# GpSimd's first scan inputs under the softplus, a value buffer of its own for the last chunk, attention's root ahead of the keys, and row copies ahead of the gate's SiLU, in a one-core decoder layer

## The edit

At the end of stage A: chunk 0's arrays and the first two rows of B are loaded earlier; GpSimd no longer waits for all stores, but for the projections, the convolution and its store; the last chunk's softplus argument gets a buffer, so that it is computed ahead of the delta of the chunk before; the carry's memset and the diagonal matrices come from VectorE right after the last delta; VectorE waits for all stores only after four scans; ScalarE no longer waits for the diagonals. In attention: `rstd` and `shift` are computed ahead of the key and value blocks, the values come first, then the keys of sequence 0, a few memsets, and the keys of the others; TensorE waits for keys only at each sequence's first scores. In the shared expert: ScalarE copies turned rows ahead of the SiLU of the same step.

```diff
@@ stage A, SyncE
+                if isinstance(i, int) and i == CHUNKS - 1:
+                    sp.wait_ge(a_xc_ok, CHUNKS * DG)
+                    for n in range(2):
+                        wait_from_one(sp, c_bb_ok, n * 16)
+                        load_b(0, n, n)
                 if in_range(i - 1, CHUNKS):
                     store(i - 1, st_delta, a_delta_ok, i, d_delta, a_delta)
-                if isinstance(i, int) and i == CHUNKS - 1:
+                if isinstance(i, int) and i == CHUNKS - 3:
                     for view, src in ((c_delta, d_delta), (c_xc, d_xc), (c_sz, d_sz)):
                         sp.dma_start(view[:, 0, :], src[0]).then_inc(c_ld, 16)
@@ scan stage, SyncE
-                    wait_apart(sp, c_dbx_ok, (c * NB + g + 1) * BGRP, ld_x[0], 2 * 16)
-                    wait_from_one(sp, c_bb_ok, (c * NB + g) * 16)
-                    load_b(c, g * BGRP, g % 2)
+                    if g >= 2 or not first_chunk(c):
+                        wait_apart(sp, c_dbx_ok, (c * NB + g - 1) * BGRP, ld_x[0], 2 * 16)
+                        wait_from_one(sp, c_bb_ok, (c * NB + g) * 16)
+                        load_b(c, g * BGRP, g % 2)
@@ GpSimd
-            all_stored(pool)
-            nc.gpsimd.memset(c_carry, 0.0).then_inc(c_dbx_ok, 2 * BGRP)
+            pool.wait_ge(a_xz_ok, CHUNKS * 8)
+            pool.wait_ge(a_xc_ok, CHUNKS * DG)
+            pool.wait_ge(a_sp_ok, CHUNKS)
+            pool.wait_ge(st_xc, CHUNKS * 16)
@@ ScalarE
-            act.wait_ge(c_set, 1)
...
+                s, half = shared_turn_at(i)
+                if s is not None:
+                    d_turned(s, half)
                 s, g = shared_at(i)
                 if s is not None:
                     d_gate(s, g)
-                s, half = shared_turn_at(i)
-                if s is not None:
-                    d_turned(s, half)
@@ TensorE
-            pe.wait_ge(x_kv_ok, 1)
+            pe.wait_ge(x_kT_ok, KD)
...
             def x_score(j):
+                if j % (SEQ // P) == 0:
+                    pe.wait_ge(x_kv_ok, j // (SEQ // P) + 1)
@@ VectorE, stage A
             def a_value(c):
                 dve.wait_ge(a_dr_ok, c + 1)
-                wait_from_one(dve, a_delta_ok, c)
+                if not is_last(c):
+                    wait_from_one(dve, a_delta_ok, c)
                 for g in range(DG):
-                    ins = ts(a_v[:, g * CHUNK:(g + 1) * CHUNK], psum[:, 7, :], ...
+                    ins = ts(v_of(c)[:, g * CHUNK:(g + 1) * CHUNK], psum[:, 7, :], ...
...
+                if is_last(i):
+                    a_value(i)
                 if in_range(i - 1, CHUNKS):
                     a_delta_step(i - 1)
                 if in_range(i, CHUNKS):
-                    a_value(i)
+                    if not is_last(i):
+                        a_value(i)
                     a_size(i)
             a_norm(0)
+            dve.wait_ge(setup, 1)
+            ts(flat(a_neg[:, :, :]), flat(a_neg[:, :, :]), -1.0, None, ALU.mult).then_inc(c_scan_ok, DG)
             rotation(dve, a_turn, *A_TURNS)
-            all_stored(dve)
-            dve.wait_ge(setup, 1)
-            v.link(ts(flat(a_neg[:, :, :]), flat(a_neg[:, :, :]), -1.0, None, ALU.mult))
+            dve.wait_ge(a_delta_ok, CHUNKS)
+            v.link(nc.vector.memset(c_carry, 0.0))
             for g in range(DG):
                 ins = ts(c_diag[:, g, :], s_ident[:, :], d_par[:, g:g + 1], None, ALU.mult)
-                if g == 0:
-                    ins.then_inc(c_scan_ok, DG)
             ins.then_inc(c_set, 1)
+            dve.wait_ge(a_sp_ok, CHUNKS)
+            dve.wait_ge(st_xc, CHUNKS * 16)
+            dve.wait_ge(st_sz, CHUNKS * 16)
...
                     scan(c, n, g)
+                    if slot == 3 and first_chunk(c):
+                        all_stored(dve)
@@ VectorE, attention
-            dve.wait_ge(x_kT_ok, KD)
+            roots(3)
+            stt(shift[:, :], mean[:, :], -1.0, rstd[:, :], ALU.mult, ALU.mult).then_inc(shift_ok, 1)
+            def x_keys(b):
+                for k in range(KD):
+                    ins = tt(x_kb[:, b, k], ...)
+                ins.then_inc(x_kv_ok, 1)
             for b in range(BATCH):
-                for k in range(KD):
-                    tt(x_kb[:, b, k], ...)
                 dve.wait_ge(x_v_ps, b + 1)
                 ... # the value block of sequence b
-            ins.then_inc(x_kv_ok, 1)
-            roots(3)
-            stt(shift[:, :], mean[:, :], -1.0, rstd[:, :], ALU.mult, ALU.mult).then_inc(shift_ok, 1)
+            dve.wait_ge(x_kT_ok, KD)
+            x_keys(0)
...
+            for b in range(1, BATCH):
+                x_keys(b)
```

More of the change, by code:

```diff
@@ L197, in decoder_layer @@
         a_tail = ar.take(2, DG, TAPS - 1)
+        a_v_last = ar.take(DG * CHUNK)
         a_words = ar.at
@@ L494, in a_stores @@
                     store(i + 1, st_xc, a_xc_ok, (i + 2) * DG, d_xc, a_xc[:, (i + 1) % 2, :])
+                if isinstance(i, int) and i == CHUNKS - 1:
[3 more added lines that the diff above has]
+                        load_b(0, n, n)
                 if in_range(i - 1, CHUNKS):
                     store(i - 1, st_delta, a_delta_ok, i, d_delta, a_delta)
-                if isinstance(i, int) and i == CHUNKS - 1:
+                if isinstance(i, int) and i == CHUNKS - 3:
                     for view, src in ((c_delta, d_delta), (c_xc, d_xc), (c_sz, d_sz)):
                         sp.dma_start(view[:, 0, :], src[0]).then_inc(c_ld, 16)
-            rotation(sp, a_stores, *A_TURNS)
-            all_stored(sp)
             C_ARRAYS = ((c_delta, d_delta), (c_xc, d_xc), (c_sz, d_sz))
@@ L514, in load_b @@
                 sp.dma_start(flat(c_bb[:, slot]), rows).then_inc(c_bb_ok, 16)
+            rotation(sp, a_stores, *A_TURNS)
+            all_stored(sp)
             NB = STATE // BGRP
@@ L1424, in a_taps, with is_last, v_of @@
                         ins.then_inc(a_tap_ok, 1)
+            def is_last(c):
+                return isinstance(c, int) and c == CHUNKS - 1
+            def v_of(c):
+                return a_v_last if is_last(c) else a_v
             def a_value(c):
                 dve.wait_ge(a_dr_ok, c + 1)
-                wait_from_one(dve, a_delta_ok, c)
+                if not is_last(c):
+                    wait_from_one(dve, a_delta_ok, c)
                 for g in range(DG):
-                    ins = ts(a_v[:, g * CHUNK:(g + 1) * CHUNK], psum[:, 7, :], w_dt[:, g:g + 1], b_dt[:, g:g + 1],
+                    ins = ts(v_of(c)[:, g * CHUNK:(g + 1) * CHUNK], psum[:, 7, :], w_dt[:, g:g + 1], b_dt[:, g:g + 1],
                              ALU.mult, ALU.add)
@@ L1437, in a_size @@
                 dve.wait_ge(a_v_ok, c + 1)
-                stt(a_av, a_v, -1.0, a_v, ALU.mult, ALU.max).then_inc(a_av_ok, 1)
+                if is_last(c):
+                    dve.wait_ge(a_ex_ok, c)
+                stt(a_av, v_of(c), -1.0, v_of(c), ALU.mult, ALU.max).then_inc(a_av_ok, 1)
             def a_delta_step(c):
@@ L1443, in a_delta_step @@
                 wait_from_one(dve, st_delta, c * 16)
-                stt(a_delta, a_v, 0.0, a_lp, ALU.max, ALU.add).then_inc(a_delta_ok, 1)
+                stt(a_delta, v_of(c), 0.0, a_lp, ALU.max, ALU.add).then_inc(a_delta_ok, 1)
             def a_turn(i):
@@ L1485, in scan @@
                     wait_from_one(dve, c_carry_ok, c * STATE + (n - STATE + 1))
-                    dve.wait_ge(c_dbx_ok, c * STATE + (n + 1 + 2 * BGRP))
+                    dve.wait_ge(c_dbx_ok, c * STATE + (n + 1))
                 dve.wait_ge(c_da_ok, c * (STATE * DG) + (n * DG + g + 1))
@@ L1572, in _ @@
             nc.vector.memset(x_vb[KEYS:P, :, :, 2 * HD + 1], 1.0)
-            dve.wait_ge(x_kT_ok, KD)
+            roots(3)
+            stt(shift[:, :], mean[:, :], -1.0, rstd[:, :], ALU.mult, ALU.mult).then_inc(shift_ok, 1)
+            def x_keys(b):
+                for k in range(KD):
+                    ins = tt(x_kb[:, b, k], x_kT[:, k, b, :].rearrange("p (o t) -> p o t", o=1).to_broadcast([P, HPT, KEYS]),
+                             x_mask.rearrange("p (h o) -> p h o", o=1).to_broadcast([P, HPT, KEYS]), ALU.mult)
+                ins.then_inc(x_kv_ok, 1)
             for b in range(BATCH):
-                for k in range(KD):
-                    tt(x_kb[:, b, k], x_kT[:, k, b, :].rearrange("p (o t) -> p o t", o=1).to_broadcast([P, HPT, KEYS]),
-                       x_mask.rearrange("p (h o) -> p h o", o=1).to_broadcast([P, HPT, KEYS]), ALU.mult)
                 dve.wait_ge(x_v_ps, b + 1)
```

## The computation

```python
xn = layernorm(x)                       # A: projections and inputs of the scan
xi, z = split(xn @ W_in)                # 512 channels each
xc = silu(causal_conv4(xi) + conv_b)
delta = softplus((xc @ W_dt) * w_dt + b_dt); B, C = xc @ W_x      # 16 states
h[t] = exp(delta*A) * h[t-1] + delta*B*xc                         # C: the scan
x += ((h @ C + D*xc) * silu(z)) @ W_out
x += attention(layernorm(x), ctx)       # X: 16 heads of 16, 64 keys a sequence
xf = layernorm(x)                       # top 8 of 64 experts a token
x += silu(xf@sh_gate) * (xf@sh_up) @ sh_down                      # D: shared expert
x += sum_k w_k * (silu(xf@gate_e) * (xf@up_e)) @ down_e           # E: routed experts
```

## Where the time went without the edit

| what | value |
| --- | --- |
| median of 3 runs | 2197.52 us (2188.93 to 2197.63) |
| the profiled execution's own time, its span | 2195.67 us, 2193.8 us |
| mean granted TensorE clock of the span | 0.931 of full |
| share of the span busy: PE, DVE, ACT, POOL | 85%, 77%, 54%, 56% |
| stage A, scan stage, attention, shared expert, experts, last sum: begin at about | 0, 236.5, 1034.7, 1310, 1526, 2075 us |
| last chunk's softplus: exp from, ln until, delta until, its store landed | 215.12, 220.34, 222.66, 226.7 us |
| ScalarE's third root ends; first scores matmul of attention starts | 1026.64 us, 1039.38 us |
| last row scatter of GpSimd issued, last shared sum ends, first expert rows loaded from | 1519.7, 1525.1, 1526.36 us |

### Its profile

How to read it: one execution, slowest core, us unless ns; L and a number is a source line. 1 busy time by engine, 2 the same in 40 slices (tenths; PEclk the granted TensorE clock), 3 DMA queues, 4 the chain that set the end, 5 groups by cost and what they waited for, 6 DMA issues and landing times.

```text
span 2193.8 us, 39167 instructions
## 1 busy us (share of the span) xinstructions
PE 1862.0 (85%) x9016; PEld 1278.5 (58%) x9016; DVE 1681.2 (77%) x3756; ACT 1190.9 (54%) x2140; POOL 1225.1 (56%) x905
## 2 busy tenths in 40 slices
PE   6994589898989899897998988898999999999600
PEld 2331346565555556565777765565888888888500
DVE  5887899998999899996579875444666666666588
ACT  3577587786777777774668664331333333333200
POOL 0000798887879787782105777765555555555400
PEclk9997799999999999999999889999999999999855
DMA  3335413122131312224993235224777668566587
GB/s 129 138 130 205 135 50 104 61 86 97 47 99 49 97 44 102 71 75 136 340 339 115 99 108 180 99 87 143 238 201 220 200 205 238 161 164 165 172 335 272
DMA packets 176861, 325.63 MB, mean 148 GB/s; under 512 B 22690, under 2 KB 130212, under 8 KB 165668
## 3 DMA queue, kind: packets, MB, share of 16 engines
q1 hardware_dynamic: 97476, 168.14, 24.0%
q10 hardware_dynamic: 51552, 78.65, 12.5%
q0 software_dynamic: 27648, 76.58, 9.4%
HBM read 173.61 MB, written 149.69 MB: 147 GB/s over the span
## 4 chain that ended last, share of the span: by engine, by line
PE 59%; DVE 19%; issue 8%; ACT 7%; DMA 4%; DVEq 1%; ACTq 1%; POOL 0%; SPq 0%; POOLq 0%
PE psum L1332 13%; DVE arena L1488 8%; PE psum L1343 6%; PE psum L1084 6%; PE psum L1051 5%; PE psum L1268 4%; PE psum L1323 3%; DMA arena<-d_outs 3%; PE psum L992 3%; PE psum L1281 2%; PE psum L995 2%; DVE arena L1505 2%; ACT arena L757 2%; PE psum L1100 2%; PE psum L1186 2%
## 5 line engine op out<-in xcount | busy, mean ns | idle before, releaser
L1488 DVE TENSOR_TENSOR_SCAN arena<-psum,arena 128x512 f32<-128x512 f32 x512 | 622.1, 1267 | 35.9 <-ACT psum L784 28.9
L629 POOL TENSOR_TENSOR arena<-arena 128x2048 f32<-128x2048 f32 x128 | 580.5, 4535 | 0.1
L667 POOL DMA_INDIRECT d_outs<-arena x320 | 306.8, 959 | 240.0 <-DVE arena L1830 130.7
L784 ACT ACTIVATE psum<-arena,a_neg 128x512 f32 (+1 forms) x512 | 350.5, 689 | 127.4 <-DVE arena L1488 123.8
L1051 PEld LDWEIGHTS psum<-s_ident,arena 128*128 128x128 f32 x2048 | 243.5, 145 | 301.3 <-ACT arena L757 113.3
L1084 PE MATMUL psum<-arena,s_ident 128*128 128x512 f32 x768 | 406.2, 612 | 0.0
L1051 PE MATMUL psum<-s_ident,arena 128*128 128x128 f32 x2048 | 312.7, 284 | 70.3 <-ACT arena L757 52.9
L1332 PE MATMUL psum<-arena 128*128 x1280 | 331.8, 382 | 0.8 <-DMA arena<-in_experts 0.8
L660 POOL DMA_INDIRECT d_rows<-arena,s_ct x256 | 249.9, 976 | 93.0 <-issue 76.1
L757 ACT ACTIVATE arena<-psum,s_ct 128x512 f32<-128x512 f32 x384 | 259.3, 676 | 47.3 <-PE psum L1051 35.1
L1822 DVE TENSOR_TENSOR arena<-arena,psum 128x128 f32<-128x128 f32 x320 | 92.2, 288 | 182.4 <-ACT arena L928 182.4
(11 more groups left out here) (208 smaller groups left out, 2802.4 us busy)
## 6 DMA issues: line engine op xcount, KB each, us to landing
d_rows<-arena SPq DMA_DIRECT2D x40, 1056.0 KB, 12.1
arena<-d_rows ACTq DMA_DIRECT2D x320, 132.0 KB
arena<-d_bc SPq DMA_DIRECT2D x128, 256.0 KB, 3.2
arena<-d_outs ACTq DMA_DIRECT2D x32, 1024.0 KB, 7.1
arena<-in_experts SPq DMA_DIRECT2D x128, 192.0 KB
arena<-d_delta SPq DMA_DIRECT2D x9, 1024.0 KB, 4.9
arena<-d_xc SPq DMA_DIRECT2D x9, 1024.0 KB, 8.0
arena<-d_sz SPq DMA_DIRECT2D x9, 1024.0 KB, 6.8
```

The lines of the kernel that those rows point to most:

```text
L629: nc.gpsimd.tensor_tensor(c_dbx[:, n % 2, :].rearrange("p (g t) -> p g t", g=DG), c_u[:, c % 2, :].rearrange("p (g t) -> p g t", g=DG), b, ...
L667: pool.indirect_dma_start(d_outs, bass.IndirectOffsetOnAxis(ap=e_idx[b], axis=0), e_o[b], None).then_inc(e_st[b], 16)
L784: nc.scalar.activation(psum[:, DA + g % DA_BANKS, :], c_delta[:, c % 2, g * CHUNK:(g + 1) * CHUNK], ACT.Exp, scale=a_neg[:, g, n:n + 1]).t ...
L1488: nc.vector.tensor_tensor_scan(c_h[:, n % HSLOTS, g, :], psum[:, DA + g % DA_BANKS, :], c_dbx[:, n % 2, g * CHUNK:(g + 1) * CHUNK], c_carr ...
```

## Timing with the edit

Change in run time: -0.68%.

With the change the kernel took 2177.65 us (median of 6 runs, 2176.39 to 2180.51) against 2195.57 us for the kernel before in the same series (2188.93 to 2197.63). The ratio is 0.9932, 95% interval 0.9916 to 0.9947: 15 us less, interval 12 to 18; the two medians stand 17.9 us apart. The profiled execution took 2176.39 us, the shortest of the six, its span is 2174.6 us against 2193.8, and the granted clock of the span is 0.937 against 0.931.

The account below looks back on a forecast made before the run. At three places everybody was taken to wait for one chain, so savings there reach the end: 9 (stage A's end) + 7 (attention) + 4 (shared expert) = 20 us less, likeliest 2177 us, range 2166 to 2188.

Parts of the forecast that it names:

- The sum: Over the whole kernel: 9 + 7 + 4 = 20 us less, or 26 us without the hold-up.
- the hold-up: Last delta and size steps each wait behind a whole GpSimd product, giving back some 6 us; chance 2 in 3.
- The end of stage A: Seam before the first scan: worth about 9 us, 14 without the hold-up; first scan near 220.5 instead of 236.5 us.
- The four diagonal multiplications: Before the first scan: 4.86 us beside GpSimd's four products, read as held up by GpSimd; about 0.7 us expected.
- the 200 to 214 us of the forecast: End of stage A: when GpSimd's products were expected to run, beside the last delta and size steps.
- So the softplus ends 3 us earlier: End of stage A: the last chunk's value step, 2.96 us, moves into an idle gap of 5.88 us.
- The third row of B: End of stage A: loaded only after all stores, which costs 1 to 2 us.
- ScalarE's wait for the shift: Attention: ScalarE idles 8.09 us for the shift; without the keys ahead of it, 7.4 us of that go.
- each later stage simply starts when the one chain in front of it ends: At all three changed places: everybody waits for one chain, so time taken off it should reach the kernel's end.
- TensorE's waits for copies: Shared expert: 5.0 us of waits for copies behind a SiLU; counted as 4 us, scatters ending some 3 us before the stage.
- The way to the other side: GpSimd's products hold VectorE up throughout the softplus, clock worse in attention and shared expert: 2203 us; slower given 0.03.

## Looking back

### Why the prediction was right, and which terms were off

**The sum.** Forecast were 2177 us (2166 to 2188) and 20 us less; measured were 2177.65 us and 15 us less by the ratio (12 to 18), 17.9 by the medians. That the forecast time was met within 1 us is luck: 2177 was 20 us below a median of three runs, 2197.52 us, the kernel before took 2195.57 us in six, and the 15 us were made up of one term that came out 2 us larger and two that came out smaller by 6.5 us together. Its terms without the hold-up, 14, 7 and 4 us, also add up to 25 us and not 26. The main cause of the gain is the end of stage A: with that part alone the kernel took 0.9950 of the time before, 11 us less, of 15. The parts alone won 11 us (stage A, 7 to 15), 3 us (attention, 1 to 5) and 1.5 us (the swap of copy and SiLU, 5 us less to 1 more); that is about 15.5 together, which fits the 15 within these intervals.

**The end of stage A: "about 9 us, 14 without the hold-up".** Right in mechanism, slightly low: the first scan started 10.8 us earlier, and 15.5 us earlier in a kernel in which GpSimd's products were kept away from VectorE's last steps of the softplus. The wait for the last store (4.0 us), `u` (4.9 us) and the first product (4.5 us) no longer stand between the softplus and the first scan, 13.9 us there became 1.1. The four diagonal multiplications fell from 4.86 to 0.88 us once GpSimd was quiet, as argued from their ending together with its four products.

VectorE's part in a chunk's softplus is three steps: the value step makes the argument from PSUM, the size step takes its absolute value for ScalarE's exp, and the delta step adds the positive part of the argument to the result of ScalarE's ln.

**The hold-up: if both the delta and the size step wait behind a whole product, some 6 us are given back, "2 in 3".** It happened to one of the two steps. The size step, 2.29 us before, took 6.58; the delta step ahead of it took 2.58 and made the product wait. GpSimd also worked later than the 200 to 214 us of the forecast: `u` started at 203.5 us, when the store of xc had landed, and the second product ended at 221.4. With the two products moved to where VectorE runs no operation with two SBUF inputs, the size step took 2.28 us and the first scan started 4.7 us earlier than in the whole change, so the 4.3 us are the product's. The Trainium skill, page "SBUF — State Buffer", section "Who interferes with whom", says that a VectorE instruction with two SBUF inputs contends with a GpSimd instruction that reads SBUF, over a port pair that both share and that is "an exclusive lock". With that the traces agree, 6.58 us beside a running product and 2.28 without. The value step, whose one tensor input is in PSUM, took 2.96 us both beside GpSimd's work on `u` and without it.

**"So the softplus ends 3 us earlier".** It ended 2.0 us later: the value step did move into the gap, but the hold-up cost 4.3 us, and the last row copy of ScalarE came 0.6 us later.

**The third row of B, loaded only after all stores, 1 to 2 us.** Right at that place: the third state's scans start 11.5 us after the first scan (237.24 and 225.72), where it was 10.0 (246.54 and 236.54). The scan stage lasted as long as before in all (first to last scan 767.6 against 767.8 us), so in these two traces it did not reach the stage's end.

**Attention: ScalarE's wait for the shift, "7.4 us of that go".** In the traces the seam, from the last scan to attention's first rows, shrank by 7.3 us in each kernel that had this part. But with it alone the whole kernel won only 3 us (ratio 0.9986, 0.9975 to 0.9997). The prediction let the seam pass to the end undiminished; the step that failed is that each later stage simply starts when the one chain in front of it ends: counted at 7 us, this term was worth 3 (1 to 5). The shared expert has a second chain, GpSimd's row scatters. They begin behind a fill of the expert rows with zeros, which starts when the scan stage is over and not when attention begins: with the attention part alone the fill began at the same time as before (1026.8 and 1026.9 us), GpSimd waited 27.6 us for it instead of 17.3, and the first scatter came 1.9 us earlier and not 7.

**The shared expert: TensorE's waits for copies are 5.0 us, the scatters end only some 3 us before the stage, "so I count 4 us".** This term was mis-sized, and for the reason that stood in the same sentence. TensorE's waits for the copies (5.0 us) did vanish, but with the swap alone the kernel won 1.5 us, not distinguishable from nothing (0.9979 to 1.0006). In the trace of the whole change the shared expert even took 3.7 us more, 213.9 against 210.2: attention had gained on the scatters, the three buffers from which they read were full, and ScalarE and VectorE waited up to 7.3 us for scatters to land, and TensorE 12.9 us for ScalarE. The test is a pair of kernels that leave out half of the row scatters, one with the whole change and one with the stage A part alone: there the attention and shared expert parts together were worth 12.8 us by the medians (9 in the traces), with all scatters 4 us by the ratios. The prediction saw that the scatters ended "only some 3 us before" and took it for a cap of its own term; it was a cap on the attention term too.

**The way to the other side** (VectorE held up at every step of the softplus, and a worse clock in attention and the shared expert) did not come as a whole: there was one hold-up of 4.3 us, and the granted clock was lower in the shared expert only, 0.95 against 0.97; in attention it was 0.94 against 0.92, over the span 0.937 against 0.931.

Left open: how much the swap alone is worth between 5 us less and 1 us more, how the 12.8 us of the pair divide between attention and the swap, and whether the zero-fill or the scatters' own pace sets where they end; an earlier zero-fill was not tried.

### What to carry to other kernels

At a seam where one stage waits for "everything stored", list what the next stage's first instruction truly needs: here 12.8 of the 13.9 us between the last softplus and the first scan were a wait and products that did not depend on that softplus, and what the seam won, 10.8 us, reached the end (11 us for this part alone), because everything behind it shifted alike. Behind a seam with a second chain beside it, measure the slack of that chain before adding the gains up: the slack, here 3 us, bounds the sum of all terms behind the seam, not only the last one. Of 7.3 and 5.0 us, 4 reached the end. And work moved under another engine's idle time is only free where the two do not read SBUF in turns.

### What the runs showed of the hardware

- Issue order decides who waits: the delta step, 0.5 us ahead of the product, took 2.58 us and the product waited (the same step took 2.53 us with no product near it, so it lost nothing to it); the size step right behind it waited 4.3 us for the product; the second product must then have waited for the size step, since the two products took 12.95 us together, 4.5 us each when run apart.
- Four 128x128 multiplications of VectorE with one SBUF tensor input took 4.86 us beside four GpSimd products and 0.88 us without them. So an operation with one such input can be held up as well, while the value step, whose tensor input is in PSUM, took 2.96 us in either case.
- An indirect scatter of 128 rows of about 1 KB kept GpSimd busy for 0.96 us, the next one started 0.30 us later, and it landed 2.4 us after its issue (median of 256); with half as many scatters each took the same 0.96 us.
